# Second half projected earlier, B's parts repeated by GpSimd, tile 0's closing chain one to two steps earlier, gelu's table ahead of z2

## The edit

On PE, `project_dt(1)` and `project(1)` move from iteration 2 to ahead of the loop (behind `turn_u(0, 3)`). In SP's queue, the three loads of C's rows (`load_c(0)`) move ahead of three of the four first `widen_c`. The three copies of `b_slots_of(1)` leave DVE and become GpSimd instructions at steps 7, 9 and 11. Most of the other preparation of the second half moves earlier in the tables of ACT, DVE, GpSimd and PE; `u_mid` moves from behind 38 decays to behind 42, past `b_rows`. Tile 0's chain moves up on DVE and PE, within the iteration too; the sums of tile 1 (`take_sums(1)`) move behind it. `SLOTS_FROM` goes from 36 to 35. The reduce that makes `places` moves ahead of the loop on DVE. On ACT, `turn_z2(0)` moves from between decays to behind the last decay and the table load.

```
@@ sync @@
-            for p in range(C_RING):
+            widen_c(0)
+            load_c(0)
+            for p in range(1, C_RING):
                 widen_c(p)
-            load_c(0)
@@ gpsimd @@
+            def b_slots_of(n):
+                pool.wait_ge(cb_lo_ready, 2)
+                pool.wait_ge(b_turned, 2)
+                pool.wait_ge(made_ready, POOL_BEFORE[B_SLOTS_AT[n] + 1])
+                parts = cb_part[STATE:P, :, later].rearrange("p s (q t) -> p q s t", t=BLOCK)
+                many = min(PARTS, SLOTS - n * PARTS)
+                nc.gpsimd.tensor_copy(b_slots[STATE:P, :, n * PARTS:n * PARTS + many, :], parts[:, :, 0:many, :]).then_inc(b_slots_ready, 1)
+                pool.wait_ge(b_slots_ready, n + 2)
...
+                for n, at in enumerate(B_SLOTS_AT):
+                    if i == at:
+                        b_slots_of(n)
@@ scalar @@
-                if d == FIRST_Z2_AFTER:
-                    turn_z2(0)
...
             nc.scalar.preload_act_table_set("gelu_and_others")
+            turn_z2(0)
@@ tensor @@
             turn_u(0, 3)
+            project_dt(1)
+            project(1)
             for i in range(1, LAST):
                 if i + 1 < STEPS:
                     show_drive(i + 1)
+                if i == ATTEND_AT[0] + 1:
+                    attend(0, ATTEND_FIRST, PLANES[0] + 1)
...
-                if i == PROJECT_AT:
-                    project_dt(1)
-                    project(1)
@@ vector @@
-                for j in range(HTILES):
-                    if i == done_at(j) + SUM_LAG:
-                        take_sums(j)
+                if i == STATS_AT[0]:
+                    close_stats(0)
+                if i == MID_AT[0]:
+                    close_mid(0)
+                if i == ENTER_AT[0]:
+                    enter_experts(0)
+                    take_sums(1)
...
-                if i == B_SLOTS_AT:
-                    b_slots_of(1)
...
+                if i == done_at(0) + SUM_LAG:
+                    take_sums(0)
@@ tables @@
-CB_HI_AFTER, SOFT_AFTER, CB_MID_AFTER, U_HI_AFTER, U_MID_AFTER, B_ROWS_AFTER = 25, 17, 28, 32, 38, 46
+CB_HI_AFTER, SOFT_AFTER, CB_MID_AFTER, U_HI_AFTER, U_MID_AFTER, B_ROWS_AFTER = 18, 13, 21, 30, 42, 41
-SLOTS_FROM = 36
+SLOTS_FROM = 35
```

More of the change, by code:

```diff
@@ L939, in turn_b @@
             def turn_b(h):
-                pe.wait_ge(b_slots_ready, h + 1)
+                pe.wait_ge(b_slots_ready, 1 + h * len(B_SLOTS_AT))
                 pe.wait_ge(cb_rest_ready, h + 1)
@@ L1168, in _ @@
                         attend(j, 0, min(ATTEND_FIRST, PLANES[j]))
-                    if i == ATTEND_AT[j] + 1:
+                    if i == ATTEND_AT[j] + 1 and j > 0:
                         attend(j, min(ATTEND_FIRST, PLANES[j]), PLANES[j] + 1)
@@ L1270, in b_slots_of @@
                 dve.wait_ge(cb_lo_ready, h + 1)
-                wait_for(dve, b_turned, 2 * h)
                 parts = cb_part[STATE:P, :, toks(h)].rearrange("p s (q t) -> p q s t", t=BLOCK)
@@ L1433, in _ @@
             u_repeat(MID, LO)
+            nc.vector.tensor_reduce(places[:, :], const["earlier"].rearrange("p (e o) -> p e o", e=EXPERTS), AXIS_X,
+                                    ALU.add).then_inc(places_ready, 1)
             mask_first_span(0)
@@ L1453, in _ @@
                     soft_positive(1)
-                if i == B_SLOTS_AT:
-                    b_slots_of(1)
-                if i == PLACES_AT:
-                    nc.vector.tensor_reduce(places[:, :], const["earlier"].rearrange("p (e o) -> p e o", e=EXPERTS), AXIS_X,
-                                            ALU.add).then_inc(places_ready, 1)
                 if i == FOLD_AT:
                     fold_last()
+                if i == done_at(0) + SUM_LAG:
+                    take_sums(0)
                 for j in range(TILES):
-                    if i == STATS_AT[j]:
+                    if i == STATS_AT[j] and j > 0:
                         close_stats(j)
-                    if i == MID_AT[j]:
+                    if i == MID_AT[j] and j > 0:
                         close_mid(j)
-                    if i == ENTER_AT[j]:
+                    if i == ENTER_AT[j] and j > 0:
                         enter_experts(j)
```

33 lines of the change are left out of this document (16 added, 17 removed).

## What the kernel has to compute

```
z  = layernorm(x); xn = rmsnorm(z) * norm_w                  # 512 tokens x 128
proj = xn @ x_proj_w.T                                       # 8 + 64 + 64 columns
delta_lo, Bs, Cs = split(proj)
delta = softplus(delta_lo @ dt_proj_w.T + dt_proj_b)         # 512 x 128
A = -exp(A_log)                                              # 128 x 64
# in chunks of 64 tokens, each from h = 0:
h = exp(dt[..., None] * A) * h + dt[..., None] * bt[:, None, :] * xt[..., None]
y = einsum('mdn,mn->md', h, ct)
x = x + layernorm((y + xn * D) @ out_proj_w.T)
z2 = layernorm(x)
gate = softmax(z2 @ w_gate.T); cw = top-2 gates, else 0       # 8 experts
h = gelu(z2 @ W1[e] + b1[e]); y = h @ W2[e] + b2[e]           # hidden width 512
x = x + layernorm(sum_e cw[:, e] * y_e)
```

## The kernel as it stood

| | |
|---|---|
| time, median of 3 runs | 197.51 us (196.2 to 197.55) |
| profiled execution | 196.72 us |
| its span on the slowest core (core 2) | 194.8 us |
| other cores' spans | 190.3 to 194.2 us |
| busy, core 2: PE / DVE / ACT / POOL | 164.6 / 146.2 / 111.5 / 83.1 us |
| DMA moved on core 2 | 11.30 MB |

### Profiler output for the unedited kernel

How to read it: one execution, slowest core, us unless ns; L and a number is a source line. 1 busy time by engine, 2 the same in 40 slices (tenths; PEclk the granted TensorE clock), 3 DMA queues, 4 the chain that set the end, 5 groups by cost and what they waited for, 6 DMA issues and landing times.

```text
span 194.8 us, 3646 instructions; the slowest of 8 cores (190.3 to 194.8 us)
## 1 busy us (share of the span) xinstructions
PE 164.6 (85%) x1231; PEld 134.2 (69%) x1232; DVE 146.2 (75%) x285; ACT 111.5 (57%) x285; POOL 83.1 (43%) x86
## 2 busy tenths in 40 slices
PE   4778279799699999919999799699998999999990
PEld 1434168698589777606778567486786889999980
DVE  6485656999999689899959999978999855323123
ACT  7289918799496999406323233132523558677640
POOL 7900221666435224021935767582775823211001
PEclk9999958999999999975589999658999999999999
DMA  5037524497764497100000000000000000000000
GB/s 87 30 68 175 123 26 97 125 262 155 157 183 138 140 234 194 43 0 2 5 0 0 0 2 3 0 0 0 5 13 0 0 3 0 15 3 0 13 3 15
DMA packets 16139, 11.30 MB, mean 58 GB/s; under 512 B 6888, under 2 KB 12664, under 8 KB 16120
## 3 DMA queue, kind: packets, MB, share of 16 engines
q1 hardware_dynamic: 16120, 11.06, 23.1%
HBM read 9.16 MB, written 0.98 MB: 52 GB/s over the span
## 4 chain that ended last, share of the span: by engine, by line
PE 39%; DVE 14%; issue 12%; ACT 7%; POOL 2%; POOLq 0%; DVEq 0%; ACTq 0%
PE h_bank L1099 9%; PE y_bank L1115 8%; DVE state L1307 5%; ACT decay L783 4%; PE c_rows L1015 4%; DVE term L1322 4%; PE drive L993 4%; PE h_bank L1032 4%; PE y_bank L1032 2%; PE drive L1115 2%; PE drive L1099 2%; PE c_rows L1099 1%; POOL y_acc L672 1%; DVE ffn_acc L1390 1%; ACT u_rows L766 1%
## 5 line engine op out<-in xcount | busy, mean ns | idle before, releaser
L1307 DVE TENSOR_TENSOR_SCAN state<-decay,drive 128x512 f32<-128x512 f32 x64 | 76.9, 1213 | 12.9 <-PE drive L993 11.5
L822 ACT ACTIVATE hidden<-h_bank,late 128x128 f32<-128x128 f32 x96 | 30.5, 363 | 42.8 <-PE h_bank L1099 42.4
L783 ACT ACTIVATE decay<-delta,a_neg 128x252 f32<-128x252 f32 (+1 forms) x88 | 45.4, 600 | 0.5 <-POOL delta L628 0.5
L672 POOL TENSOR_TENSOR y_acc<-y_acc,term 128x512 f32<-128x512 f32 x28 | 35.4, 1269 | 19.6 <-DVE term L1322 19.6
L661 POOL TENSOR_TENSOR term<-state,c_wide 128x512 f32<-128x512 f32 x16 | 20.4, 1276 | 36.2 <-DVE state L1307 36.2
L1099 PE MATMUL h_bank<-z2T,w_up 128*128 128x128 f32 x192 | 35.2, 310 | 0.0
L993 PE MATMUL drive<-b_spread,u_rows 128*128 128x128 bf16 x256 | 27.2, 234 | 8.2 <-DVE state L1307 3.7
L1099 PEld LDWEIGHTS h_bank<-z2T,w_up 128*128 128x128 f32 x192 | 28.0, 210 | 6.1 <-ACT hidden L822 3.5
L1115 PE MATMUL y_bank<-w_down,hidden 128*128 128x128 f32 x192 | 28.4, 296 | 3.9 <-DVE ffn_acc L1390 3.3
L1322 DVE TENSOR_TENSOR term<-state,c_rows 128x512 f32<-128x512 f32 x44 | 29.4, 668 | 1.0 <-PE c_rows L1015 0.8
L993 PEld LDWEIGHTS drive<-b_spread,u_rows 128*128 128x128 bf16 x256 | 20.1, 106 | 13.8 <-DVE state L1307 5.0
(11 more groups left out here) (175 smaller groups left out, 189.0 us busy)
## 6 DMA issues: line engine op xcount, KB each, us to landing
c_wide<-c_full_dram SPq DMA_DIRECT2D x16, 256.0 KB, 4.8
w_up<-in_W SPq DMA_DIRECT2D x8, 256.0 KB
w_down<-in_W SPq DMA_DIRECT2D x8, 256.0 KB
b_spread<-b_rep SPq DMA_DIRECT2D x24, 32.0 KB, 2.3
c_full_dram<-hidden SPq DMA_DIRECT2D x2, 256.0 KB, 3.5
x_in<-in_x SPq DMA_DIRECT2D x2, 128.0 KB, 2.8
out<-z_tok SPq DMA_DIRECT2D x4, 64.0 KB, 1.6
c_parts_dram<-cb_part SPq DMA_DIRECT2D x2, 96.0 KB, 4.1
```

Source lines behind the costliest of these rows:

```text
L672: nc.gpsimd.tensor_tensor(sums, sums, term_of(i), ALU.add).then_inc(term_added, 1)
L783: nc.scalar.activation(decay[:, slots, :, n, 1:CHUNK], steps.rearrange("p (h w t) -> p h w t", w=HCHUNKS, t=CHUNK)[:, :, :, 1:CHUNK], ACT. ...
L822: nc.scalar.activation(hidden[:, unit % HIDDEN_RING, :], up_bank(unit)[:, 0:P], ACT.Gelu, bias=b_up[:, e, k:k + 1]).then_inc(hidden_ready, 1)
L1307: nc.vector.tensor_tensor_scan(state[:, i % STATE_RING, :], decay[:, decay_slot(h, g), w, :, :].rearrange("p n t -> p (n t)"), drive[i % 2 ...
```

## Expected

PE and DVE, waiting for each other in steps 4 to 31, with ACT near the path, half-clock stretches and a slowest core were taken as limits; 3.0 + 3.6 + 0.8 + 0.9 + 1.5 = 9.8 us gave 187.7 us, range 183.8 to 192.8.

## On the chip

Faster: a run takes 3.9% less time than it did.

The changed kernel takes **189.78 us** (median of 4 runs, 188.78 to 190.02) beside 197.17 us (196.2 to 197.55) before it: a ratio of 0.9613, 95% interval 0.9529 to 0.9698, so about 7.4 us faster. Forecast were 187.7 us, with a range of 183.8 to 192.8. The sign and the range held; of the 9.8 us of the sum 2.1 to 2.4 did not come. The profiled execution took 189.76 us. In some executions of any kernel here the cores of one die show a lower clock than those of the other: the times given are medians of all runs, and the ratios with their intervals go by the runs without that.

A forecast was written before the change was run, and what follows sets the result against it.

The forecast's parts named there:

- Term A: Start: projection moved into PE's idle gap and C's rows loaded sooner bring scan 4 forward; 3.0 us (1.6 to 3.3).
- Term B: Steps 4 to 31: copies off DVE and ACT's waits gone, PE the remaining limit; 3.6 us (2.0 to 4.8).
- The new wait behind `u_mid`: Near step 16: GpSimd's `u_lo` waits for `u_mid`, now behind `b_rows`, so scan 19 waits 1.2 us.
- The copies on GpSimd: Steps 7 to 11: B's copies take 1.0 to 1.9 us each on GpSimd, costing nothing on the path.
- that rival: GpSimd's copies, priced by its z normalising row, are the bound; kernel not faster, about 197.5 us; chance 0.06.
- The bound from below: Copies on GpSimd: each costs no less than the 0.8 us that DVE takes for one.
- Term C: Tile 0's chain: z2 comes 3.2 us sooner, with tile 1's sums taken behind it; 0.8 us (0 to 1.5).
- Term D: Experts' slots: two more lie beside the steps, two fewer in the last stretch; 0.9 us (0.6 to 0.9).
- Term E: Slowest core: its third half-clock stretch follows a PE wait that the slots' earlier start removes; 1.5 us (0 to 3.7).
- One of the forecast's own signs of being wrong: Late steps: several cores at half clock past 120 us would show the forecast wrong.
- The rival that a slow core falls at a new place: Slowest core falls to half clock at a new place, adding 3.1 us: 190.8 us; chance 0.06.
- The rival without falls: Tile 0's chain: the clock never falls there, saving 3.7 us more: 184.0 us; chance 0.13.

The follow-up runs named there:

- e7: Changed kernel with its start undone: second half projected at step 2, first load of C's rows behind all four widenings; 194.00 us.
- e2: Kernel before with the start alone changed: second half projected ahead of the loop, C's first load behind the first widening; 196.06 us, ratio 0.9936.
- e3: Changed kernel with the three copies of the second half's B parts back on DVE, in one piece at step 11; 191.50 us.
- e8: Changed kernel with tile 0's chain at its old steps and order, and the experts' slots from step 36; 192.37 us.
- e5: Changed kernel with the experts' slots starting at step 36 again instead of 35, nothing else; 188.34 us.
- e6: Changed kernel with 21 filler matmuls of zeros where PE idles, in tile 0's chain and later; 185.23 us, ratio 0.9453.
- e10: e6 with more fillers behind step 37 and at step 62 (28 in all), and `u_mid` after 38 decays instead of 42; 183.58 us, ratio 0.9337.

## Afterwards

### Why the prediction was right, and where it was short

- **Term A, 3.0 us.** Scan 4 at 27.5 us, no DMA wait, projection hidden: all as worked out. At scan 32 the start is worth 4.0 us in the changed kernel (e7), and alone 3.0 us or more on the two cores of e2 that keep full clock. On the other six 1.5 or 3.0 us of it go to a fall near 50 us, which the forecast did not weigh.
- **Term B, 3.6 us.** By the medians, steps 4 to 32 take 43.3 us instead of 47.1, but a part of that is the clock of steps 4 to 8, which goes with the start. From scan 8 to 32 it is 3.1 us (40.1 to 37.0). Of these 2.55 stand between scans 12 and 16, where the copies were (8.19 us before on core 0, 5.64 now); the rest stands with the new order on ACT and GpSimd, which was not tried alone. A and B together were 6.6 and came to 7.0, as 4.0 and 3.1 rather than 3.0 and 3.6. The size was right for the place, but its reading was not: the forecast took the 2.40 us for the copies' own time, and that is 0.83 us (e3). e3, which has them on DVE where GpSimd idles, gives up only 0.5 us of the 2.55.
- **The new wait behind `u_mid`** came where it was forecast: GpSimd idle until 48.4 us (forecast 47.3), scan 19 waiting 0.64 us instead of 1.2, scan 20 0.43.
- **The copies on GpSimd** took 0.61 us for 512 elements and 0.82 for 768, below the forecast's 1.0 to 1.9: the normalising row was no guide, and that rival fell. (Two-input rows run at 0.4 of that row's price per element, not at a third.) The bound from below, DVE's 0.8 us a copy, held by luck: undisturbed, DVE makes one in 0.29 to 0.36 us. The Trainium skill's "GPSIMD Engine Reference", "4.1 Engine selection", has one input at about line rate. The copies took close to the estimate of 0.8 us by it, but that estimate went by DVE's disturbed copies; beside the 0.36 us of e3 GpSimd is 2.3 times slower.
- **Term C, 0.8 us.** z2 comes 6.2 us behind scan 32 (71.39 to 77.63) instead of 9.7, 3.5 us closer for 3.2 forecast. At equal clock that is worth 0.75 us (e8 beside e5). The whole of it was 4.0 us, with more and longer second falls, where PE idles 2.49 us for z2; how much of the 3.3 us between is due to them was not measured apart.
- **Term D, 0.9 us.** The stretch behind scan 63 is 0.8 us shorter for it. Yet in time it had the wrong sign: the later start is 1.6 us faster (e5).
- **Term E, 1.5 us, is the step that failed.** It said that the slowest core's third stretch at half clock hangs on the 1.82 us wait at step 50, that the even steps remove it, and that all spans come within 2 us. The wait did go (on core 2 the idle times of step 52 are 0.53 and 0.43 us), but cores fell near 107, 115 and 121 us all the same, with idle times of 0.18 to 0.96 us ahead, and spans lie 7.6 us apart. The slowest core is 187.8 us where the sum has 185.0. One of the forecast's own signs of being wrong, several cores at half clock past 120 us, came true: four are. The trace before spoke against the term already. The same wait stands on all its cores, 1.8 us on seven and 1.33 on one, and only core 2 falls behind it. Core 0 doesn't:

```profile
122.96 1.13 PE L1115 MATMUL y_bank<-w_down,hidden 128*128 128x128 f32 x8 [1.82 <-DVE ffn_acc L1390]
...
122.00:134.00 12.00, 10.33 (x77) 7.80 (x77) 11.89 (x21) 3.55 (x12) 8.49 (x8) 1.00 0.00 0
```

e6 and e10 show what stands in its place: with the short idle times filled too the clock stays up, so falls come behind short idle times as well, and not behind this one long wait alone. Why one core falls behind an idle time and another doesn't stays open.
- **The rival that a slow core falls at a new place** (0.06) is the nearest to what happened, in size too (190.8 forecast, 189.8 measured). It had too small a chance, since the falls before were read as one wait each.
- **The rival without falls** gave 184.0 us. The changed kernel isn't it; e10, with fillers, has no such falls and takes 183.6 us. That the two times agree is in part luck: the forecast had 3.7 us for it, and from the changed kernel to e10 it is 6.4. The Trainium skill's "TensorE: Matmul & The Clock Gate", "Part 1: The HAM clock gate", says that activity is what lifts the throttled state. The runs agree that more activity holds it off.
